# Stack transfers paced over slots, values queued ahead, and a wider spacing of the hyperbolic maximum

**Profile.** One profiled execution on the slowest core, in us unless ns is written; L12 is line 12 of the kernel. 1 busy time (PEld: TensorE's weight loads), 2 busy tenths in 40 slices (PEclk: granted clock), 3 DMA queues, 4 the chain that ended last, 5 costly groups with the idle time before them and its releaser, 6 DMA issues. The chain is left out here.

```text
span 4181.5 us, 48657 instructions
## 1 busy us (share of the span) xinstructions
PE 2772.3 (66%) x15484; PEld 1212.4 (29%) x15484; DVE 2429.4 (58%) x4451; ACT 2896.4 (69%) x3381; POOL 1855.2 (44%) x1277
## 2 busy tenths in 40 slices
PE   4545513778778587778867776767777663656646
PEld 2433311222222222222222222222222112545535
DVE  4666532777777567755747773656676214464464
ACT  1444322889899599999878989969899992242332
POOL 3212201656666466666645656646566751010110
PEclk9778755998989889888888897978889776777677
DMA  2122229010110502020320202050000004011000
GB/s 70 62 69 80 85 70 134 10 30 15 17 28 2 79 5 42 3 42 3 46 36 2 43 3 42 2 79 4 9 3 3 4 2 115 20 40 47 13 20 20
DMA packets 105241, 146.40 MB, mean 35 GB/s; under 512 B 46192, under 2 KB 81136, under 8 KB 105072
## 3 DMA queue, kind: packets, MB, share of 16 engines
q1 hardware_dynamic: 105072, 144.21, 16.8%
HBM read 91.76 MB, written 52.43 MB: 34 GB/s over the span
## 5 line engine op out<-in xcount | busy, mean ns | idle before, releaser
L1075 DVE TENSOR_REDUCE b_mxp<-b_side 128x1 f32<-128x512 f32 (+3 forms) x1600 | 902.8, 607 | 453.7 <-PE b_side L840 239.2
L919 ACT ACTIVATE b_E<-b_score 128x1024 f32<-128x1024 f32 x960 | 850.5, 886 | 207.6 <-PE b_score L797 105.8
L991 POOL TENSOR_TENSOR b_A<-b_A,b_M 128x1024 f32<-128x1024 f32 (+3 forms) x320 | 646.5, 2034 | 659.0 <-ACT b_A L948 636.2
L793 PE MATMUL b_score<-b_QS,b_KS 102*128 102x512 bf16 (+3 forms) x1920 | 612.9, 391 | 351.5 <-ACT b_E L919 254.3
L836 PE MATMUL b_side<-b_KS,b_QS 102*128 102x512 bf16 (+3 forms) x1600 | 562.0, 380 | 226.9 <-DVE b_mxp L1075 128.6
L976 POOL TENSOR_TENSOR b_EH<-b_A 128x1024 f32<-128x1024 f32 (+3 forms) x320 | 518.9, 1636 | 359.6 <-DVE b_A L1087 359.4
L817 PE MATMUL b_out<-b_E,b_V 128*17 128x512 f32 (+3 forms) x3840 | 532.9, 630 | 0.1
L981 POOL TENSOR_TENSOR b_A<-b_A,b_EH 128x1024 f32<-128x1024 f32 (+3 forms) x160 | 415.1, 2594 | 193.2 <-ACT b_EH L930 192.8
L942 ACT ACTIVATE b_A<-b_A,k_eps_dis,k_root 128x512 f32<-128x512 f32 (+3 forms) x640 | 427.3, 742 | 0.0
L1041 DVE TENSOR_TENSOR b_A<-b_A,b_EH 128x1024 f32<-128x1024 f32 (+3 forms) x160 | 209.9, 1312 | 307.8 <-ACT b_EH L930 306.9
L1087 DVE TENSOR_SCALAR b_A<-b_side 128x512 f32<-128x512 f32 (+3 forms) x640 | 358.6, 603 | 44.5 <-PE b_side L847 38.2
(11 more groups left out here) (206 smaller groups left out, 3909.0 us busy)
## 6 DMA issues: line engine op xcount, KB each, us to landing
parts<-a_TS SPq DMA_DIRECT2D x8, 3264.0 KB
b_QS<-parts SPq DMA_DIRECT2D x96, 256.0 KB
b_KS<-parts SPq DMA_DIRECT2D x16, 768.0 KB
v_dram<-a_V SPq DMA_DIRECT2D x4, 2176.0 KB, 8.1
b_V<-v_dram SPq DMA_DIRECT2D x16, 544.0 KB, 28.3
a_X<-x SPq DMA_DIRECT2D x4, 2048.0 KB, 13.3
b_KS<-parts SPq DMA_DIRECT2D x16, 512.0 KB
y_dram<-b_YT SPq DMA_DIRECT2D x64, 128.0 KB, 2.0
```

Source lines behind the costliest of these rows:

```text
L793: ins = t.matmul(score[half][:, x, c0:QT], KS[0:KROWS, at, h, kb * P:(kb + 1) * P], QS[0:KROWS, at, h, qt * QT + c0:(qt + 1) * QT], start= ...
L919: a.activation(E[:, n % 2, 2 * half:2 * half + 2, c0:QT], score[half][:, :, c0:QT], ACT.Exp).then_inc(e_ready, 1)
L991: ins = g.tensor_tensor(x, x, M[:, hh, c0:QT], ALU.subtract)
L1075: v.tensor_reduce(mxp[:, j * G + h, c:c + 1], src[:, 0:wide], AX_X, ALU.min if g == HYP_G else ALU.max).then_inc(side_free, 1)
```

**Timings so far.**

- time, median of 3 runs: 4192.64 us (4192.23 to 4193.8)
- the profiled execution: 4183.71 us, span 4181.5 us
- ScalarE (ACT) busy: 2896.4 us, 69% of the span
- TensorE (PE) busy: 2772.3 us, 66%
- VectorE (DVE) busy: 2429.4 us, 58%
- GpSimd (POOL) busy: 1855.2 us, 44%
- DMA moved: 146.40 MB in 105241 packets, mean 35 GB/s

**Task.**

```python
def _hyp_attn(q, k, v, curv):
    eps = 1e-06
    tq = jnp.sqrt(1.0 / curv + jnp.sum(q * q, axis=-1, keepdims=True))
    tk = jnp.sqrt(1.0 / curv + jnp.sum(k * k, axis=-1, keepdims=True))
    inner = jnp.einsum('bhtd,bhsd->bhts', q, k) - tq * jnp.swapaxes(tk, -1, -2)
    arg = jnp.maximum(-curv * inner, 1.0 + 1e-07)
    dis = jnp.sqrt(1.0 / curv) * jnp.arccosh(arg)
    scores = 1.0 / (eps + dis) + _causal_bias(q.shape[-2], k.shape[-2], q.dtype)
    return jnp.einsum('bhts,bhsd->bhtd', jax.nn.softmax(scores, axis=-1), v)

outs.append(_sdpa(q[:, :N1], k[:, :N1], v[:, :N1], 1.0 / math.sqrt(HD)))
outs.append(_hyp_attn(q[:, N1:N1 + N2], k[:, N1:N1 + N2], v[:, N1:N1 + N2], curvature))
qn = q[:, N1 + N2:] / jnp.maximum(jnp.linalg.norm(q[:, N1 + N2:], axis=-1, keepdims=True), 1e-12)
kn = k[:, N1 + N2:] / jnp.maximum(jnp.linalg.norm(k[:, N1 + N2:], axis=-1, keepdims=True), 1e-12)
outs.append(_sdpa(qn, kn, v[:, N1 + N2:], math.sqrt(HD)))
```

**Modification.**

`load_stack` no longer issues its 15 transfers in one go; it can issue a part of them, and `paced` issues one every second slot. In each slot of SyncE's program the transfers of values come before those of stacks. The side plan lets the chunks of a stack begin 40 slots (HYP, MIX) or 74 slots (STD) after the slot at which its buffer counts as free, instead of 26. The steps of the hyperbolic maximum, which began at slots 0, 1, 2, 2, 3, 4 of their chain with `spread` at 5, now begin at 0, 2, 3, 5, 6, 8 with `spread` at 9; the first chain keeps the tight spacing.

```diff
--- before.py
+++ after.py
@@ -56,9 +56,34 @@
 NK = B * NU
 HYP_FIRST, HYP_LAST = 6, NSLOT - 2
 PERIOD = ("log", "root", "values", "dist", "logdist", "inverse")
-LOADING = 26
+
+PACE = 2
+LOADING = {HYP_G: 40, MIX_G: 40, STD_G: 74}
+
+
+STEPS, TIGHT = (0, 2, 3, 5, 6, 8, 9), (0, 1, 2, 2, 3, 4, 5)
 SIDE_US, EARLY_US, EARLY = 2.1, 3.0, 6
 TAKE_US, ADD_US, CHUNK_US, MISC_US = 0.68, 1.1, 0.6, 0.69
+
+
+def stack_rows():
+
+
+    rows, row = [], 0
+    for n in (3, 2, 1):
+        rows += [("k", HD * row, 0, HD * n), ("k", 6 * HD + row, 3 * HD, n)]
+        rows += [("q", HD * to, HD * (3 - n), HD) for to in range(row, row + n)]
+        rows.append(("q", 6 * HD + row, 3 * HD + 3 - n, n))
+        row += n
+    return rows
+
+
+STACK_ROWS = stack_rows()
+STACK_DMAS = len(STACK_ROWS)
+
+
+def chain_steps(b, qt):
+    return TIGHT if (b, qt) == (0, 0) else STEPS
 
 
 def plain_slot(b, g, qt, kb):
@@ -100,7 +125,7 @@
             for h in range(G):
                 flow[s + h // 2].append(("spread", b, qt, h))
                 load[s + h // 2] += MISC_US
-            chain[b, qt] = s - 5
+            chain[b, qt] = s - chain_steps(b, qt)[-1]
     ends = []
     for b in range(B):
         for g in range(NG):
@@ -127,7 +152,7 @@
                         for h in range(MAX_HEADS[g])]
                 if g != HYP_G:
                     some += [("split", b, g, qt)] + [("rows", b, g, qt, hp) for hp in range(MAX_HEADS[g] // 2)]
-                tiles.append((due, g, 0 if b == 0 else free + LOADING, some))
+                tiles.append((due, g, 0 if b == 0 else free + LOADING[g], some))
     s, left = 0, EARLY_US
     while tiles:
         ready = [t for t in tiles if t[2] <= s]
@@ -683,30 +708,22 @@
             heads = slice(0, G) if half is None else slice(2 * half, 2 * half + 2)
             return buf[:, n % 3 if buf is A else 0, heads, c0:QT]
 
-        STACK_DMAS = 3 * 2 + 6 + 3
 
         with nc.Block() as block:
             @block.sync
             def _(sp):
-                def load_stack(b, g):
-
-                    q, kk = (d["parts_h"][b, qk, G * g:G * g + G, :, :] for qk in range(2))
+                def load_stack(b, g, some=range(STACK_DMAS)):
+
                     at = stack_at[b, g]
-                    row = 0
-                    for n in (3, 2, 1):
-                        for to, r, rows in [(HD * row, 0, HD * n), (6 * HD + row, 3 * HD, n)]:
-                            sp.dma_start(KS[to:to + rows, at, :, :],
-                                         kk[:, r:r + rows, :].rearrange("h r t -> r h t")
-                                         ).then_inc(stack_loaded[at], 16)
-
-                        r = 3 - n
-                        for slot in range(row, row + n):
-                            sp.dma_start(QS[HD * slot:HD * slot + HD, at, :, :],
-                                         q[:, HD * r:HD * r + HD, :].rearrange("h r t -> r h t")
-                                         ).then_inc(stack_loaded[at], 16)
-                        sp.dma_start(QS[6 * HD + row:6 * HD + row + n, at, :, :],
-                                     q[:, 3 * HD + r, :].partition_broadcast(n)).then_inc(stack_loaded[at], 16)
-                        row += n
+                    for i in some:
+                        side, to, row, rows = STACK_ROWS[i]
+                        part = d["parts_h"][b, "qk".index(side), G * g:G * g + G, :, :]
+                        if side == "k" or rows == HD:
+                            src = part[:, row:row + rows, :].rearrange("h r t -> r h t")
+                        else:
+                            src = part[:, row, :].partition_broadcast(rows)
+                        sp.dma_start((KS if side == "k" else QS)[to:to + rows, at, :, :], src
+                                     ).then_inc(stack_loaded[at], 16)
 
                 def load_v(b, g):
                     sp.dma_start(V[:, v_at[b, g], :, :], d["v_dram"][b, g, :, :, :]).then_inc(v_loaded[v_at[b, g]], 16)
@@ -740,31 +757,41 @@
                     if g != STD_G:
                         load_v(0, g)
 
+                def paced(s, first, b, g):
+
+                    i, rest = divmod(s - first, PACE)
+                    if rest == 0 and 0 <= i < STACK_DMAS:
+                        load_stack(b, g, [i])
+
+                third = 2 * NP // 3
                 for s in range(SLOTS_ALL):
                     b, at = s // BSLOT, s % BSLOT
-                    more = b + 1 < B
-                    if b < B and at == 2 * NP // 3 + 2:
-                        wait_products(b, COS_G)
-                        load_v(b, STD_G)
-                        if more:
-                            wait_scores(b, COS_G)
-                            load_stack(b + 1, COS_G)
-                    if more and at == 2 * 2 * NP // 3 + 2:
-                        wait_scores(b, MIX_G)
-                        load_stack(b + 1, HYP_G)
-                        wait_products(b, MIX_G)
-                        load_v(b + 1, COS_G)
-                    if 0 < b < B and at == 2:
-                        wait_scores(b - 1, STD_G)
-                        load_stack(b, MIX_G)
-                        wait_products(b - 1, STD_G)
-                        load_v(b, MIX_G)
-                        wait_scores(b - 1, HYP_G)
-                        load_stack(b, STD_G)
                     for what, n in passes.get(s - 3, []):
                         if what == "values" and n % NU == NU - 1 and n + 1 < NK:
                             wait_products(n // NU, HYP_G)
                             load_v(n // NU + 1, HYP_G)
+                    if b < B and at == third + 2:
+                        wait_products(b, COS_G)
+                        load_v(b, STD_G)
+                    if b + 1 < B and at == 2 * third + 2:
+                        wait_products(b, MIX_G)
+                        load_v(b + 1, COS_G)
+                    if 0 < b < B and at == 2:
+                        wait_products(b - 1, STD_G)
+                        load_v(b, MIX_G)
+                    if b + 1 < B:
+                        if at == third + 4:
+                            wait_scores(b, COS_G)
+                        if at == 2 * third + 2:
+                            wait_scores(b, MIX_G)
+                        paced(at, third + 4, b + 1, COS_G)
+                        paced(at, 2 * third + 2, b + 1, HYP_G)
+                    if 0 < b < B:
+                        if at == 4:
+                            wait_scores(b - 1, STD_G)
+                            wait_scores(b - 1, HYP_G)
+                        paced(at, 4, b, MIX_G)
+                        paced(at, 4 + PACE * STACK_DMAS, b, STD_G)
                     for task in flow[s]:
                         if task[0] == "untranspose":
                             store(task[1])
@@ -901,10 +928,10 @@
                         a.activation(w0, w0, ACT.Ln, bias=k["m_one"][:, :]).then_inc(hyp_act, 1)
                         act.wait_ge(hyp_act, m + 1)
                         a.activation(w0, w0, ACT.Exp, scale=0.5).then_inc(hyp_act, 1)
-                    elif part == 2:
+                    elif part == 3:
                         act.wait_ge(hyp_dve, n + 3)
                         a.activation(w1, w1, ACT.Ln).then_inc(hyp_act, 1)
-                    elif part == 4:
+                    elif part == 5:
                         act.wait_ge(hyp_dve, n + 5)
                         a.activation(w1, w1, ACT.Ln).then_inc(hyp_act, 1)
                         act.wait_ge(hyp_act, m + 4)
@@ -960,7 +987,9 @@
                     for what, n in passes.get(s, []):
                         PASS[what](n)
                     for (b, qt), first in chain.items():
-                        largest_scores(b, qt, s - first)
+                        for part in (1, 3, 5):
+                            if s - first == chain_steps(b, qt)[part]:
+                                largest_scores(b, qt, part)
 
             @block.gpsimd
             def _(pool):
@@ -1028,7 +1057,7 @@
                     elif part == 2:
                         dve.wait_ge(hyp_act, m + 2)
                         v.tensor_tensor(w1, w1, w0, ALU.add).then_inc(hyp_dve, 1)
-                    elif part == 3:
+                    elif part == 4:
                         dve.wait_ge(hyp_act, m + 3)
                         v.tensor_tensor(w1, w1, k["root"][:, :].unsqueeze(1).to_broadcast([P, JB, G]),
                                         ALU.mult).then_inc(hyp_dve, 1)
@@ -1128,7 +1157,9 @@
                         side_task(task, before)
                         before = bank_of.get(task, before)
                     for (b, qt), first in chain.items():
-                        least_a(b, qt, s - first)
+                        for part in (0, 2, 4):
+                            if s - first == chain_steps(b, qt)[part]:
+                                least_a(b, qt, part)
 
 
 def block_experts(nc, k, d):
```

**Estimate beforehand.** The prediction took ScalarE in the attention stage as the engine with least slack, idle mostly where something upstream holds TensorE. Seams 75 plus small steps 40 minus side work 10 gave 105 us off 4192.6: about 4088 us, between 4050 and 4130.

**After the run.** The edit saved 2.3% of the run time.

| | before | after |
|---|---|---|
| time, median of 4 runs | 4193.08 us | 4097.92 us (4084.0 to 4100.92) |
| profiled execution | 4183.71 us | 4084.0 us |
| ratio to before, 95% interval | | 0.9767 (0.9744 to 0.9789) |

What follows compares the result with a forecast made beforehand.

Steps and rivals of the forecast that it cites:

- 75 us from the borders between batches: At the three seams of the attention stage, waits for stores and values nearly vanish, counted as 75 us saved.
- the step from 108 to 75: At the seams, 107.6 us of waits partly overlap and short masked units leave ScalarE some idle time: 75 us counted.
- 40 us from more room for the small steps of the hyperbolic maximum: ScalarE's 63.9 us of waits for these steps in the attention stage: 40 us counted, some falling into seams or other waits.
- 10 us lost by the later start of side work: In the attention stage's side plan, side work packed into fewer slots costs 10 us.
- The sum: Over the whole kernel, 75 + 40 - 10 = 105 us saved, from 4192.6 to about 4088 us; faster given 0.93.
- The way to the other side: Bunched side work grows weight loads' 495.5 us wait for VectorE by 124 us: about 4212 us; slower given 0.04.
- behind two whole stacks in the one queue: At the seams, transfers queued there hold the engines: VectorE waits 57.2 us for stores, TensorE 50.4 us for values.
- get in between single transfers of a stack: At the seams, stores and values let in this way make 107.6 us of waits nearly vanish.

**Why the prediction was right.**

The prediction was 4088 us (4050 to 4130); the kernel took 4097.92 against 4193.08 before. The main cause is that at the three borders between batches nothing urgent stands behind two whole stacks of q and k any more: a transfer of values landed 28.3 us after its issue before and 3.8 us after the change (medians). In the kernel before, all five engines stood still for 24 us at the first border (busy 0.00 in every window from 1400 to 1424 us) while only transfers ran; the 16 slots of a border took 63 us on average, after the change 41. With the borders alone mended (values first, each stack sent whole after the urgent transfers, side work still begun early, 26 slots after a buffer is free and 36 for one group, and the small steps still tight) the kernel took 4118.4 us, 73 us less.

The claims, one by one:

- *75 us from the borders between batches.* Right: 73 us (4118.4 against 4191.8 us). The waits for stores and for hyperbolic values, 57.2 and 50.4 us, are gone from the trace of the changed kernel. That they overlap, so that 75 and not 108 us count, held as well: with only the stores moved to ScalarE's queue VectorE's wait for them fell to 12.6 us, yet the kernel gained 4 us, because the values still held the borders. The prediction gave no row for the step from 108 to 75, so the closeness of the hit is partly luck.
- *40 us from more room for the small steps of the hyperbolic maximum.* 30 us with side work begun early (4118.4 to 4088.1 us), 37 with it begun late (4135.3 to 4097.9), 17 in the kernel before with nothing else changed. ScalarE's waits for these steps fell from 71.1 to 6.9 us in the whole span, and of what was removed in each case (67, 85 and 63 us, the second from an execution 19 us above its median) not quite half reached the end, in the kernel before a quarter. Part of the rest became waits for scores: with side work begun early these grew from 142.8 to 172.2 us when the steps were widened.
- *10 us lost by the later start of side work.* 9 us with wide steps (4088.1 us early, 4097.0 late, both with stacks sent whole at the twelfth slot). But this term isn't a constant: 17 us with tight steps (4118.4 and 4135.3), and 35 us when it was put alone into the kernel before (4225.34 us). There it lengthened both the borders and the wait for the small steps, which rose from 71.1 to 89.7 us. The forecast was right in the setting that counts, but by luck: it had no ground in a row.
- *The sum.* 73 + 30 - 9 = 94 us, measured 95; forecast 105. Nearly all of the 10 us by which it missed are the small steps: 30 for 40. This sum holds for one order of the changes, each measured with those named before it in place. It doesn't show that the terms add: each put alone into the kernel before they give 73, 17 and -35 us, in all 55. Mended borders and wider steps make the later start cheap.
- *The way to the other side*, that bunched side work would lengthen the weight loads' wait for VectorE by 124 us, did not happen: 472.7 us after, 495.5 before.

What the prediction said of the mechanism needs two corrections. It named transfers "behind two whole stacks in the one queue". With the stores sent from ScalarE's queue instead, and nothing else changed, they were issued in 0.38 us, yet landed 22.5 and 24.5 us later at the first border, against 2.0 us for the median store, and the kernel took 4188.6 us. So a queue of its own does not free them while the shared DMA engines are full; their share was 1.05 in the 24 us from 1398. The Trainium skill states the sharing in "DMA: Bandwidth & Descriptors", section Issuing engines are not separate DMA queues: transfers started by different engines run on the same 16 DMA engines and interleave. This trace agrees: from 1409 to 1419 us 394 packets of the loads and 395 of the stores moved, but a store's packet holds 256 bytes and a load's 3.3 KB on average. A store's 528 packets, which took 0.8 us with the other queue empty, so need some 13 us (an estimate from these counts). The rest of the delay stays open.

Nor is it, as the prediction had it, that stores and values get in between single transfers of a stack. With both stacks sent whole at the twelfth slot of a batch, after the urgent stores and values, the kernel took 4097.0 us, the same as with one transfer every second slot. Sent whole at the fourth slot it took 4159.5 us: the hyperbolic values stood behind them at two borders (waits of 62.9 us in all, landing after 29.0 and 30.1 us) and came ahead of them at the third (landing after 4.9 us), which cost nothing, although two stores there landed 26 and 27 us after their issue. So what gained is that what the next units wait for comes first, the hyperbolic values above all; the order alone shows that.

**What to carry to other kernels.**

Look for stretches in which every engine is idle and the DMA share is at 1: there, list what has just been issued and send what is needed in the next few us first, and bulk after it; spreading the bulk out brought nothing more here (4097.9 us spread, 4097.0 in one go). The same look at the start of the stage gave another 33 us, by sending the columns that the first units need ahead of the rest. Of 63 to 85 us of waits removed from the busiest engine only 17 to 37 us reached the end here, so weigh such a term down; of two waits that overlap, freeing one alone can give next to nothing (4 us here); and terms that share a schedule (start of side work, room between steps) have to be measured in the setting in which they will run.

**What the runs showed of the hardware.**

- A full DMA load need not slow the engines: with a share of 1.03 and 142 GB/s, TensorE was busy 24.2 and ScalarE 24.6 of 28 us, and the kernel lost nothing (4097.0 against 4097.9 us).
- SyncE runs ahead and then is held at the issue itself: at the first border of the kernel before, issuing the hyperbolic values took 13.73 us and the store behind them 3.90 us, where at this border of the changed kernel these issues took 0.36 to 0.40 us. The last line is that store by itself (issue time in ns, minimum, median and maximum):

```profile
1394.89 2.02 SPq L732 DMA_DIRECT2D y_dram<-b_YT  x1
1396.96 13.73 SPq L712 DMA_DIRECT2D b_V<-v_dram  x1
...
L732 SPq DMA_DIRECT2D y_dram<-b_YT x1: 3897/3897/3897, 1410.8 to 1410.8; - x1
```

- A program order of transfers "one every second slot" sets no rate between two waits: SyncE issued eight of them in 4.0 us (1384.91 to 1388.93).
- While SyncE's and ScalarE's queues both had work, packets moved one for one (394 and 395 in 10 us), though one queue's held 3.3 KB on average and the other's 256 bytes. So a store of 528 small packets is slow beside large ones: some 13 us by these counts, 0.8 us alone.
